# A fused attention step with a new order of work on each engine, its loops unrolled, and the values' parts summed in the scores' bank

**Profile.** One profiled execution on the slowest core, in us unless ns is written; L12 is line 12 of the kernel. 1 busy time (PEld: TensorE's weight loads), 2 busy tenths in 40 slices (PEclk: granted clock), 3 DMA queues, 4 the chain that ended last, 5 costly groups with the idle time before them and its releaser, 6 DMA issues.

```text
span 1101.9 us, 20677 instructions
## 1 busy us (share of the span) xinstructions
PE 985.4 (89%) x6779; PEld 685.3 (62%) x6779; DVE 732.0 (66%) x1105; ACT 596.2 (54%) x1008; POOL 585.7 (53%) x483
## 2 busy tenths in 40 slices
PE   4995889999999998999999989999999999978998
PEld 1334566666666666666666666666666666646776
DVE  1351577787777776877787768777877777783333
ACT  1335566656565655565566656655565655334341
POOL 0304875665576556655665666556655556441221
PEclk8898899999999999999999989999999999989999
DMA  7670012101210220022102210221010003101321
GB/s 259 259 282 20 20 58 68 29 21 58 68 34 17 65 66 27 21 66 67 31 22 59 67 32 21 59 67 31 20 59 20 21 20 102 67 2 44 105 80 57
DMA packets 34293, 68.61 MB, mean 62 GB/s; under 512 B 5074, under 2 KB 14298, under 8 KB 30723
## 3 DMA queue, kind: packets, MB, share of 16 engines
q1 hardware_dynamic: 34178, 67.22, 19.8%
HBM read 46.23 MB, written 4.19 MB: 46 GB/s over the span
## 4 chain that ended last, share of the span: by engine, by line
PE 57%; POOL 26%; DVE 5%; issue 5%; ACT 4%; SPq 1%; DMA 1%; DVEq 0%; POOLq 0%; ACTq 0%
POOL work L364 13%; POOL work L362 13%; PE bank L1125 11%; PE bank L1077 8%; PE bank L1126 8%; PE bank L1079 7%; PE bank L1007 5%; PE bank L1149 4%; PE bank L1051 4%; PE bank L1151 3%; PE bank L1013 3%; DVE acc L880 2%; ACT work L556 2%; PE bank L1286 1%; DVE wo L897 1%
## 5 line engine op out<-in xcount | busy, mean ns | idle before, releaser
L880 DVE SCALAR_TENSOR_TENSOR acc<-bank,wo_scale,acc 128x512 f32<-128x512 f32 x512 | 367.8, 746 | 47.4 <-PE bank L1126 45.8
L548 ACT ACTIVATE bank<-bank,ratio 128x512 f32<-128x512 f32 x384 | 243.2, 666 | 234.2 <-PE bank L1079 232.9
L1077 PE MATMUL bank<-hT_hi,w 128*128 128x512 f32 x640 | 271.0, 423 | 12.6 <-DVE ctx_lo L870 6.5
L1079 PE MATMUL bank<-hT_lo,w 128*128 128x512 f32 x640 | 255.6, 399 | 0.0
L1125 PE MATMUL bank<-ctx_hi,wo 128*128 128x512 f32 x512 | 224.3, 438 | 13.8 <-DVE ctx_lo L870 6.4
L362 POOL TENSOR_TENSOR work<-work,con 128x512 f32<-128x512 f32 x128 | 164.8, 1288 | 95.5 <-ACT work L556 95.5
L1126 PE MATMUL bank<-ctx_lo,wo 128*128 128x512 f32 x512 | 202.2, 395 | 0.0
L364 POOL TENSOR_TENSOR work<-work,con 128x512 f32<-128x512 f32 x128 | 163.7, 1279 | 10.0
L1077 PEld LDWEIGHTS bank<-hT_hi,w 128*128 128x128 f32 x640 | 122.3, 191 | 69.6 <-DVE ctx_lo L870 18.0
L1125 PEld LDWEIGHTS bank<-ctx_hi,wo 128*128 128x128 f32 x512 | 96.8, 189 | 101.1 <-DVE acc L880 78.1
L1079 PEld LDWEIGHTS bank<-hT_lo,w 128*128 128x128 f32 x640 | 122.6, 192 | 20.9
(11 more groups left out here) (115 smaller groups left out, 1248.2 us busy)
## 6 DMA issues: line engine op xcount, KB each, us to landing
acc<-in_x_taps SPq DMA_DIRECT2D x12, 1040.0 KB, 7.0
w<-in_qw SPq DMA_DIRECT2D x48, 256.0 KB, 4.4
wo_land<-in_wo SPq DMA_DIRECT2D x8, 1024.0 KB, 5.2
work<-plain_k SPq DMA_DIRECT2D x64, 128.0 KB, 2.3
work<-work SPq DMA_DIRECT2D x64, 128.0 KB, 2.3
work<-in_x_taps SPq DMA_DIRECT2D x4, 1040.0 KB, 4.7
work<-in_x SPq DMA_DIRECT2D x8, 512.0 KB, 3.2
out_x<-acc SPq DMA_DIRECT2D x16, 256.0 KB, 2.7
```

Source lines behind the costliest of these rows:

```text
L548: nc.scalar.activation(q_bank[h][:, :], q_bank[h][:, :], ACT.Copy, scale=scale_of(buf, C_Q + h, kt)).then_inc(q_scaled, 1)
L880: nc.vector.scalar_tensor_tensor(out=at, in0=(s_bank, v_bank)[k % 2][:, :], scalar=wo_scale[:, bass.ds(g * PARTS + KT * h + k, 1)], in1=at ...
L1077: nc.tensor.matmul(dst[:, :], at, hT(hT_hi, kt, blk * BLOCK, BLOCK), start=kt == 0, stop=False, skip_group_check=kt > 0)
L1079: return nc.tensor.matmul(dst[:, :], at, hT(hT_lo, kt, blk * BLOCK, BLOCK), start=False, stop=True, skip_group_check=kt > 0)
```

**Timings so far.**

- time, median of 3 runs: 1109.63 us (1107.36 to 1111.75)
- the profiled execution: 1104.11 us, its span 1101.9 us
- TensorE matmuls busy: 985.4 us, 89%
- VectorE busy: 732.0 us, 66%
- ScalarE busy: 596.2 us, 54%
- GpSimd busy: 585.7 us, 53%
- chain that ended last: PE 57%, POOL 26%, DVE 5%, issue 5%, ACT 4%
- mean granted TensorE clock: 0.953 of full speed

**Task.**

```python
h = cond_conv(x)                            # 2048 tokens = 64 batches x 32, width 512
q = dequant_matmul(h, qw_q, scales_q)       # 32 heads of 128; w = (qw - 8) * scale per 128 rows
k = dequant_matmul(h, qw_k, scales_k)       # 8 kv heads, each for 4 query heads
v = dequant_matmul(h, qw_v, scales_v)
q, k = rope(q), rope(k)                     # x * cos + rotate_half(x) * sin
scores = einsum('bhqd,bhkd->bhqk', q, k) / sqrt(128)   # causal, within 32 tokens
ctx = einsum('bhqk,bhkd->bhqd', softmax(scores), v)
x = x + dequant_matmul(ctx, qw_o, scales_o)
x = x + lora_ffn(cond2(x))
```

**Patch.** The hardware loops over groups (TensorE, ScalarE, VectorE) are gone: all engines run straight code for all 32 steps. The orders inside a step are new. TensorE starts with the four first parts of the queries, spreads nine of the output units between the other query parts, then mixes keys, values and the other output units, and ends with the context of step n and the scores of step n + 1 (they stood near the start of the next step). The four parts of the values go one by one through `t_bank`, the bank of the scores, and VectorE adds parts 1 to 3 to `vT`; the output units have `s_bank` and `v_bank` for themselves. Keys are projected a whole step ahead. GpSimd now makes the cosine product of the keys and three of the four cosine products of the queries, VectorE the fourth (`POOL_COSINES = 3`). The conversions of the weights are spread over the steps, VectorE clears `acc` before the first step, and the scales are in one table that is read directly, so the copies of each group's ratios on ScalarE are gone.

```diff
+        scale = sb("scale", [P, KV_HEADS * CHUNKS, KT])
+        scale_inv = sb("scale_inv", [P, KV_HEADS * CHUNKS, KT])
...
             load_v(1)
             swap_k(0)
             turn_k(0)
+            swap_k(1)
             for n in range(STEPS - 1):
-                swap_k(n + 1)
                 turn_k(n + 1)
                 g, b = n // BLOCKS, n % BLOCKS
+                if b == 0 and 0 < g < KV_HEADS - 1:
+                    load_v(g + 1)
                 if b == 1 and g + 1 < KV_HEADS:
                     sp.wait_ge(wo_ready, REP * (g + 1))
                     load_wo(g + 1)
-                if b == 2 and g + 2 < KV_HEADS:
+                if b == 3 and g + 2 < KV_HEADS:
                     load_qk(g + 2)
-                if b == 3 and g + 2 < KV_HEADS:
-                    load_v(g + 2)
-                if n == STEPS - 3:
+                if n + 2 < STEPS:
+                    swap_k(n + 2)
...
-            def rope_q(n, h):
+            def cosine_q(n, h):
 
                 pool.wait_ge(q_out, REP * n + h + 1)
                 used(pool, scores_done, n)
                 nc.gpsimd.tensor_tensor(head(cos_q, h), head(sin_q, h), cosine, ALU.mult).then_inc(q_cos, 1)
+
+            def sine_q(n, h):
+
                 pool.wait_ge(q_cos, REP * n + h + 1)
                 nc.gpsimd.tensor_tensor(head(sin_q, h), head(sin_q, h), minus_sine, ALU.mult).then_inc(q_sin, 1)
+
+            def cosine_k(n):
+                pool.wait_ge(k_out, n + 1)
+                used(pool, k_roped, n)
+                nc.gpsimd.tensor_tensor(cos_k.rearrange(bq, b=BPB), plain_k.rearrange(bq, b=BPB), cosine,
+                                        ALU.mult).then_inc(k_cos, 1)
...
+                g, b = n // BLOCKS, n % BLOCKS
+                more = g + 1 < KV_HEADS
+                cosine_k(n + 1)
+                turn_k(n + 1)
+                if more and b < 3:
+                    take_qk(g + 1, 2 * b)
                 softmax_less_max(n)
-                turn_k(n + 1)
+                add_k(n + 1)
+                if more and b < 2:
+                    take_qk(g + 1, 2 * b + 1)
+                if more and b == 3:
+                    take_wv(g + 1)
                 softmax_norm(n)
-                add_k(n + 1)
                 for h in range(REP):
-                    rope_q(n + 1, h)
-
-            def group(g, clears=()):
-                take_qk(g + 1, C_K, C_Q, C_Q + 1)
-                body(g * BLOCKS)
-                for b in clears:
-                    clear(b)
-                take_qk(g + 1, C_Q + 2, C_Q + 3)
-                body(g * BLOCKS + 1)
-                body(g * BLOCKS + 2)
-                take_wv(g + 1)
-                body(g * BLOCKS + 3)
+                    if h < POOL_COSINES:
+                        cosine_q(n + 1, h)
+                    sine_q(n + 1, h)
 
             take_qk(0, *range(QK))
             take_wv(0)
-
-            def clear(b):
-
-                nc.gpsimd.memset(acc[:, :].rearrange("p (k b n) -> p k b n", k=KT, b=BLOCKS)[:, :, b:b + 1, :],
-                                 0.0).then_inc(acc_zero, 1)
-
-            pool.wait_ge(conv_done, TILES)
-            clear(0)
+            cosine_k(0)
             turn_k(0)
             add_k(0)
             for h in range(REP):
-                rope_q(0, h)
-            group(0, clears=(1, 2, 3))
-            for g in range(1, KV_HEADS - 1):
-                group(g)
-            base = (KV_HEADS - 1) * BLOCKS
-            body(base)
-            body(base + 1)
+                sine_q(0, h)
+            for n in range(STEPS - 1):
+                body(n)
...
-            def first_v(n, buf):
-
-                act.wait_ge(v_done, KT * n + 1)
+                nc.scalar.activation(plain_k, k_bank[:, :], ACT.Copy,
+                                     scale=scale_of(n // BLOCKS, C_K, KT - 1)).then_inc(k_out, 1)
+
+            def first_v(n):
+
+                act.wait_ge(v_part, KT * n + 1)
                 used(act, vt_done, n)
-                nc.scalar.activation(vT, s_bank[:, :], ACT.Copy, scale=v_first[buf][:, :]).then_inc(v_added, 1)
+                nc.scalar.activation(vT, t_bank[:, :], ACT.Copy, scale=scale_of(n // BLOCKS, C_V, 0)).then_inc(v_added, 1)
...
-            def body(n, b, g, buf, last=False):
-
-                next_buf = 1 - buf if b == BLOCKS - 1 else buf
-                k_buf = 1 - buf if b >= BLOCKS - 2 else buf
-                rescale_k(n + 1, next_buf, 2)
-                rescale_q(n + 1, next_buf, 0)
-                take_k(n + 1, next_buf)
-                rescale_q(n + 1, next_buf, 1, (0, 1))
+            def body(n):
+
+                k = n + 2 < STEPS
+                rescale_q(n + 1, 0)
+                rescale_q(n + 1, 1)
+                if n == 0:
+                    rescale_q(1, 2)
                 exps(n)
-                rescale_q(n + 1, next_buf, 1, (2, 3))
-                rescale_q(n + 1, next_buf, 2, (0, 1))
-                rescale_q(n + 1, next_buf, 2, (2, 3))
-                copy_v(n)
-                for h in range(REP):
-                    take_q(n + 1, next_buf, h)
-                if b == 1 and not (isinstance(g, int) and g == KV_HEADS - 1):
-                    next_scales(g + 1, 1 - buf)
-                    act.wait_ge(ratio_ok, 2 * (g + 2))
-                if not last:
-                    rescale_k(n + 2, k_buf, 0)
-                first_v(n + 1, next_buf)
-                context_hi(n, (0,))
-                if not last:
-                    rescale_k(n + 2, k_buf, 1)
-                context_hi(n, (1, 2, 3))
-
-            act.wait_ge(v_scale_in, 16)
+                if n:
+                    rescale_q(n + 1, 2)
+                else:
+                    copy_v(0)
+                take_q(n + 1, 0)
+                take_q(n + 1, 1)
+                if n:
+                    copy_v(n)
+                take_q(n + 1, 2)
+                take_q(n + 1, 3)
+                for kt in range(KT - 1):
+                    if k:
+                        rescale_k(n + 2, kt)
+                    if kt == 0:
+                        first_v(n + 1)
+                if k:
+                    take_k(n + 2)
+                context_hi(n)
...
+            def clear(b):
+
+                nc.vector.memset(acc[:, :].rearrange("p (k b n) -> p k b n", k=KT, b=BLOCKS)[:, :, b:b + 1, :],
+                                 0.0).then_inc(acc_zero, 1)
+
+            def cosine_q(n, h):
+
+                dve.wait_ge(q_out, REP * n + h + 1)
+                used(dve, scores_done, n)
+                used(dve, q_cos, REP * n + h)
+                plain, product = (part.rearrange("p (b h q) -> p b h q", b=BPB, h=REP)[:, :, h, :] for part in (sin_q, cos_q))
+                nc.vector.tensor_tensor(product, plain, cosT.rearrange(bq, b=1).to_broadcast([P, BPB, SEQ]),
+                                        ALU.mult).then_inc(q_cos, 1)
 
...
-            def scale_v(n, g, slices=range(1, KT)):
-
-                for k in slices:
-                    i = KT * n + k
-                    dve.wait_ge(v_done, i + 1)
-                    dve.wait_ge(v_added, i)
-                    nc.vector.scalar_tensor_tensor(out=vT, in0=(s_bank, v_bank)[k % 2][:, :],
-                                                   scalar=v_scale[:, bass.ds(g * KT + k, 1)], in1=vT,
-                                                   op0=ALU.mult, op1=ALU.add).then_inc(v_added, 1)
+            def scale_v(n, k):
+
+                dve.wait_ge(v_part, KT * n + k + 1)
+                dve.wait_ge(v_added, KT * n + k)
+                nc.vector.scalar_tensor_tensor(out=vT, in0=t_bank[:, :], scalar=scale_of(n // BLOCKS, C_V, k), in1=vT,
+                                               op0=ALU.mult, op1=ALU.add).then_inc(v_added, 1)
 
...
-            def body(n, next_g, prev=None, wo_group=None):
+            def body(n):
 
                 def add(*units):
-                    if prev:
-                        for u in units:
-                            add_out(n - 1, *prev, u // KT, (u % KT,))
-                            if u % KT == KT - 1 and wo_group is not None:
-                                take_wo(wo_group, u // KT)
+                    for u in units if n else ():
+                        p = n - 1
+                        add_out(p, p // BLOCKS, p % BLOCKS, u // KT, (u % KT,))
+                        if u % KT == KT - 1 and n % BLOCKS == 0:
+                            take_wo(n // BLOCKS, u // KT)
 
                 turn_scores(n)
-                add(0, 1)
+                add(0)
                 softmax_max(n)
-                add(2, 3)
-                times_cos_k(n + 1)
-                add(4, 5)
+                add(1, 2, 3)
                 softmax_sum(n)
                 softmax_reciprocal(n)
-                add(6, 7, 8, 9, 10, 11)
+                add(4, 5)
                 turn_probs(n)
-                add(12, 13, 14, 15)
-                scale_v(n + 1, next_g, (1,))
-                context_lo(n, (0, 1))
```

(267 more changed lines are left out.)

88 lines of the change are left out of this document (24 added, 64 removed).

**Effect.** The edit cost 3.2% of the run time.

The kernel went from 1110.69 us (median of 4) to 1146.63 us (1144.41 to 1147.17, 4 runs): ratio 1.0316, 95% interval 1.0273 to 1.0359. It is slower by 36 us.

A forecast was written before the change was run, and what follows sets the result against it. Bound by a chain across engines, not one full engine: take, GpSimd, cosine, additions and scores sum to 28.0 to 29.3 us a step; 1.8 us more over 31 steps is 56 us, so 1165 us, 8 in 10 between 1115 and 1190.

The forecast's parts named there:

- The rival: In the follow-up runs: TensorE's new order, scores behind a chain of values in one bank, sets the step; no chance given.
- this wait: VectorE, before its cosine in each step: about 3 us idle until GpSimd's third cosine ends, holding the two output banks.
- The growth of the step: Inside the 32 steps: 1.8 us a step more at the likeliest 28.5 us, 56 us over 31 steps.
- The 26.7 us of before: Step length of the kernel before, taken as eighteen steps in 480 us.
- end of the scores until ScalarE takes head 0 of the queries: TensorE after the scores: 13.1 us before, behind 24 units of two matmuls; now behind 20, so 10.0 to 11.3 us.
- the take, with hand-over: ScalarE taking head 0 from TensorE in each step: 0.70 us.
- GpSimd's five products, with hand-over: GpSimd's operations after the take, up to its third cosine: 5 x 1.29 = 6.45 us.
- VectorE's cosine: The fourth cosine product of the queries, on VectorE after GpSimd's third cosine: 0.69 us.
- nine additions, until the scores start: VectorE behind its cosine: output sums 10 to 15 and three value additions, 9 x 0.746 = 6.7 us.
- the scores: TensorE's scores, closing the cycle after the last value addition: 3.44 us.
- The ends: Outside the steps: weight conversions, acc clears and earlier last scores change them a few us either way; unrolling moves little.
- The other side: VectorE reaches its cosine late, wait hidden; step loses 1.6 us, 48 us less, 1060 us; faster given 0.17.

**Why the prediction was right in its direction and cause, and where its terms missed.**

**The main cause.** The changed kernel is slower because in each step VectorE stands idle in front of one product, and its stop passes on to TensorE. VectorE makes one of the four cosine products of the next step's queries. It may start it only when GpSimd has finished its own three, since both count on one semaphore, and VectorE works in order, with six output additions and three value additions behind it. So in each step it stands 3.45 us, both output banks stay full, TensorE stops for 4.3 us and its next matmuls run at the lower clock. With only the semaphore of that product made its own, the kernel took 982.0 us instead of 1146.6 us; with only the product moved behind the additions, 1023.0 us; with it given to GpSimd, 971.6 us. The rival is that the new order of TensorE makes the step long, since the scores stand behind four parts of the values that pass one by one through the scores' bank (VectorE sums them in SBUF, not in that bank). It expected at least 1120 us in all three and is out. Without the wait the rest of the change is worth a lot: the kernel takes 11.5% less than the kernel before, some 9 to 12 us of it from the earlier start. Which of the new orders brings the rest was not tried apart.

**The forecast.** It said 1165 us, in a range from 1115 to 1190; measured were 1146.6 us. It named this wait as the cause, put it at about 3 us, and said which additions and banks it would hold. The trace agrees: 3.45 us. That the time came out within 20 us of the forecast is in part luck, since errors of the terms and of the ends cancelled, as the next parts show.

**The growth of the step.** Forecast were 1.8 us more a step; over 28 inner steps the traces show 27.17 before and 29.12 after, 1.95 more. The profiled execution of the kernel before was 6.6 us quicker than the median, so in a median one the growth is smaller, by up to 0.2 us. Both levels were forecast about half a microsecond too low. The 26.7 us of before came from dividing a window of 480 us by 18 waits that do not fill it evenly; the starts of the scores, 28 steps apart, give the step without that error.

**The cycle, term by term.** From one start of the scores to the next, in one step of the changed kernel (scores at 618.75 and 646.91 us, one of the shortest) and as a mean of its 28 inner steps:

| part | forecast, us | this step, us | mean, us |
|---|---|---|---|
| end of the scores until ScalarE takes head 0 of the queries | 10.0 to 11.3 | 9.8 | 9.9 |
| the take, with hand-over | 0.70 | 0.77 | 0.77 |
| GpSimd's five products, with hand-over | 6.45 | 6.6 | 6.6 |
| VectorE's cosine | 0.69 | 1.66 | 1.67 |
| nine additions, until the scores start | 6.7 | 7.3 | 8.2 |
| the scores | 3.44 | 2.0 | 1.9 |
| sum | 28.0 to 29.3 | 28.2 | 29.1 |

Three terms were mis-sized, and their errors cancelled in part. The scores were priced from a stretch of the chain in which TensorE ran at its lower clock: their blocks of eight matmuls took 0.43 us there and 0.22 us in the changed kernel's step. In the kernel before they took 2.0 us in half of the steps and 3.7 us at most. The cosine was priced by a product that reads one operand from PSUM; this one has both in SBUF and runs beside a GpSimd product. Its median is 1.74 us in the changed kernel, and 0.68 us in the kernel where it runs with GpSimd waiting for it. The stretch of the nine additions was priced as nine times the time of one. It takes 7.3 to 9.5 us. A part of the excess is that the additions wait for TensorE, which comes out of its stop at the lower clock; the sum had no price for that. In the step of the table the lower clock lasts 3.3 us from the end of the stop and the scores start 6.5 us after it; in the step before it lasts 4.6 us and they start 7.2 us after. In every fourth step VectorE also converts output weights in this stretch. How the whole excess splits was not tried apart.

**The ends: the step of the sum that failed.** The forecast was that they move by a few microseconds either way. The start gained 11.5 us up to the scores of step 2 (the third), where nothing of that size was in the sum. By the profiled executions the 28 steps cost 54.7 us, the start gave 11.5 us of it back, and the rest down to the 36 us of the medians is the quicker profiled execution of the kernel before. In the kernel before, VectorE's second instruction waits 13.6 us for a table of scales, of which it computes ratios, and the table's transfer is queued behind four megabytes of the convolution's input; the bias of the convolution is computed behind it, so ScalarE does not start before 21.7 us. The change moves these ratios behind the fourth tile of the convolution, which was not priced. Putting them back costs the changed kernel 9.6 us (1156.2 us); the same move in the kernel before, alone, gains 8.6 us (1098.4 us). In the changed kernel ScalarE starts at 6.6 us. Unrolling, the clears and the last scores were forecast to move little, and the end of the kernel from step 30 on is the same within 0.2 us; they were not tried one by one.

**The other side was priced far too small.** If the wait were hidden, the forecast was a gain of 48 us, to 1060 us, by taking away only the 1.6 us a step that the scores waited for GpSimd. In truth the new order with the wait gone takes 23.8 us a step, 3.4 us less than before, and 982 us. Part of what was missed is TensorE's clock: 0.97 of full speed inside the steps before, 0.91 in the changed kernel, 1.00 with the wait gone. Of the 3.4 us, 1.6 were forecast, and the clock's rise from 0.97 to 1.00 is about 0.8 (an estimate, 0.03 x 27.17). What the remaining 1 us a step comes from stays open. The earlier start adds to the difference in the whole time.

**What to carry to other kernels.**

When one operation in an in-order engine's list waits for another engine, price the wait with everything that stands behind it, not with the operation: here one product on VectorE, meant to spare GpSimd 1.3 us, cost 5.6 us a step (1146.6 us with it, 971.6 us without, over 31 steps). Two engines that produce parts of one thing should not count on one semaphore if that orders them; a semaphore each, or a place later in the list, gives most of it back. And read the first instructions of each engine for a wait on a load that nothing needs yet.

**What the runs showed of the hardware.**

- **TensorE's clock falls in a stop of 4.3 us, so that the stop costs more than its length.** After 4.32 us of idle time the first matmul of 512 columns took 0.80 us until the next, and those behind it came at 0.43 us instead of 0.23 us, seven in all from 640.42 to 643.71 us: 3.3 us instead of 1.6 us. So this stop cost 4.3 + 1.7 = 6.0 us. After the stop of the step before, eleven came at the lower pace, 611.58 to 616.2 us: 4.6 us instead of 2.5 us. The granted clock in the two stretches, the third number from the end of each row, was 0.53 and 0.50 of full speed, the level of 1.2 GHz for nearly all of it:

```profile
640.40:643.70 3.30, 3.28 (x8) 2.66 (x9) 2.34 (x4) 0.66 (x1) 0.64 (x1) 0.53 0.00 0
611.60:616.10 4.50, 4.50 (x11) 3.53 (x12) 3.38 (x5) 0.66 (x1) 0.51 (x1) 0.50 0.00 0
```

  The Trainium skill, page "TensorE: Matmul & The Clock Gate", section "What's actually happening", has the array at 1.2 GHz after idle time. The trace agrees: behind each stop of 4.3 to 4.5 us in these steps the granted clock is at its lower level for a while.
- **A VectorE product with both operands in SBUF is slowed by GpSimd.** The same instruction, 128x512, in the changed kernel, where a GpSimd product starts at nearly the same time (637.90 and 637.96 us in one step), in the one where it stands behind the value additions and GpSimd waits for it, and in the one with a semaphore of its own, where it starts while a GpSimd product is running (ns, minimum, median and maximum):

```profile
L826 DVE TENSOR_TENSOR work<-work,con x35: 692/1744/1747, 85.3 to 986.1; 128x512 f32<-128x512 f32 x35
```

```profile
L826 DVE TENSOR_TENSOR work<-work,con x35: 671/680/1744, 85.2 to 869.2; 128x512 f32<-128x512 f32 x35
```

```profile
L832 DVE TENSOR_TENSOR work<-work,con x35: 681/1390/1567, 84.6 to 821.9; 128x512 f32<-128x512 f32 x35
```

  The additions, which read a bank in PSUM and one operand in SBUF, take 738 ns in the changed kernel, and 735 to 737 ns in the two without the wait; two of them from 639.62 us on, beside a GpSimd product from 639.78 to 641.04 us, take 1.40 us together. The Trainium skill, page "SBUF — State Buffer", section "Who interferes with whom", says that a VectorE instruction with two SBUF inputs contends with a GpSimd instruction that reads SBUF, and one with at most one SBUF input, outside the two-port modes, does not. Both halves agree with these rows.
